# Maxima of four heads on four row tiles at once, from a shared pool of five PSUM banks

**Trace summary.** One profiled execution on the slowest core, in us unless ns is written; L12 is line 12 of the kernel. 1 busy time (PEld: TensorE's weight loads), 2 busy tenths in 40 slices (PEclk: granted clock), 3 DMA queues, 4 the chain that ended last, 5 costly groups with the idle time before them and its releaser, 6 DMA issues.

```text
span 1612.0 us, 33258 instructions
## 1 busy us (share of the span) xinstructions
PE 1496.2 (93%) x11422; PEld 1222.5 (76%) x11422; DVE 938.8 (58%) x1438; ACT 943.2 (59%) x2055; POOL 1075.7 (67%) x917
## 2 busy tenths in 40 slices
PE   4899999999999999999999999999999863999997
PEld 4777777878787877777877777877787643899996
DVE  6556656565656565656665656565665549444443
ACT  5466566666666666666666666666666451555554
POOL 3366867676767676767677767767766661577675
PEclk9999999999999999999999999999999975999999
DMA  7656767676767676767676767676765675577785
GB/s 197 104 90 105 126 110 127 110 127 110 130 112 134 109 133 107 131 110 131 112 131 110 128 111 130 112 129 113 133 113 98 110 244 88 115 146 147 132 147 91
DMA packets 113266, 199.29 MB, mean 124 GB/s; under 512 B 19872, under 2 KB 49152, under 8 KB 112976
## 3 DMA queue, kind: packets, MB, share of 16 engines
q1 hardware_dynamic: 98864, 165.81, 55.7%
q0 software_dynamic: 14240, 31.35, 10.8%
HBM read 64.29 MB, written 38.66 MB: 64 GB/s over the span
## 4 chain that ended last, share of the span: by engine, by line
PE 60%; POOL 21%; issue 9%; DVE 4%; ACT 4%; DMA 1%; POOLq 0%; SPq 0%; ACTq 0%; DVEq 0%
POOL psum_p L512 14%; PE M L345 8%; PE M L346 8%; PE M L347 7%; PE S L1588 7%; PE X L1565 7%; PE O L1604 6%; POOL ctx_l L496 3%; ACT pr L807 2%; POOL x_res L528 2%; PE X L1836 2%; PE X L1834 2%; PE X L1835 2%; PE M L1853 2%; PE M L1855 2%
## 5 line engine op out<-in xcount | busy, mean ns | idle before, releaser
L512 POOL TENSOR_TENSOR psum_p<-psum_p,pr 125x896 f32<-125x896 f32 x254 | 536.1, 2111 | 171.6 <-ACT pr L807 148.2
L1089 DVE TENSOR_REDUCE mx<-X 128x1 f32<-128x752 f32 x448 | 421.2, 940 | 365.0 <-PE X L1565 363.1
L807 ACT ACTIVATE pr<-S 125x448 f32<-125x448 f32 x768 | 394.7, 544 | 212.2 <-PE S L1588 199.1
L1588 PEld LDWEIGHTS S<-qst,kst 128*125 128x125 f32 x1536 | 234.6, 189 | 117.2 <-ACT pr L807 60.2
L1588 PE MATMUL S<-qst,kst 128*125 128x224 f32 x1536 | 286.4, 291 | 31.8 <-ACT pr L807 26.2
L1565 PE MATMUL X<-kh_s,q_own 128*128 128x376 f32 x896 | 242.1, 351 | 5.9 <-DVE mx L1089 5.8
L1604 PE MATMUL O<-pr,v 125*32 125x224 f32 x3072 | 188.3, 364 | 1.7 <-ACT pr L807 1.7
L1565 PEld LDWEIGHTS X<-kh_s,q_own 128*128 128x128 f32 x896 | 146.1, 191 | 43.9 <-issue 34.8
L509 POOL TENSOR_TENSOR psum_p<-pr 125x896 f32<-125x896 f32 x64 | 135.3, 2115 | 64.9 <-ACT pr L807 64.9
L496 POOL TENSOR_TENSOR ctx_l<-ctx_r,ctx_h 128x750 fp32r<-128x750 f32 x48 | 85.3, 1806 | 66.3 <-ACT ctx_h L722 66.3
L345 PE MATMUL M<-ctx_h,wk_h 128*128 128x376 f32 (+1 forms) x384 | 128.8, 335 | 0.2 <-POOL ctx_l L496 0.2
(11 more groups left out here) (242 smaller groups left out, 2947.1 us busy)
## 6 DMA issues: line engine op xcount, KB each, us to landing
kst<-kh_s SPq DMA_DIRECT2D x128, 375.0 KB, 7.8
kst<-kl_s SPq DMA_DIRECT2D x64, 375.0 KB, 10.4
ctx_r<-ctxT SPq DMA_DIRECT2D x48, 375.0 KB, 12.3
qst<-qh_s SPq DMA_DIRECT2D x128, 112.0 KB, 2.8
rows_d<-x_res SPq DMA_DIRECT2D x32, 448.0 KB, 11.1
w_l<-w SPq DMA_DIRECT2D x16, 512.0 KB, 7.5
x_ln<-x SPq DMA_DIRECT2D x17, 448.0 KB, 11.0
qst<-ql_s SPq DMA_DIRECT2D x64, 112.0 KB, 3.0
```

What stands on the lines that cost most here:

```text
L512: pool.tensor_tensor(out=total, in0=total, in1=tiles[half], op=ALU.add).then_inc(sum_step, 1)
L807: act.activation(pr[0:KP, (3 * g + p) % 2, j, :, :], S[0:KP, n % SB, 0:2 * NQ].rearrange("p (i n) -> p i n", i=2), ACT.Exp).then_inc(exp_d ...
L1089: dve.tensor_reduce(mx[:, u:u + 1], X[:, :, 0:HALF[0][1]], AX.XY, ALU.max).then_inc(max_done, 1)
L1588: last = pe.matmul(S[0:KP, n % SB, NQ * h:NQ * (h + 1)], kst[:, i, j, o:o + KP], qst[:, i, j, :], start=True, stop=True)
```

**Old kernel.**

| | before |
|---|---|
| median of 3 runs | 1619.45 us (1619.24 to 1623.16) |
| the profiled execution | 1613.78 us, span 1612.0 us |
| TensorE matmul busy | 1496.2 us (93%) |
| VectorE busy | 938.8 us (58%) |
| ScalarE busy | 943.2 us (59%) |
| GpSimd busy | 1075.7 us (67%) |
| mean granted TensorE clock | 0.974 |
| chain that ended last | PE 60%, POOL 21%, issue 9%, DVE 4%, ACT 4% |

**Task.**

```python
def xattn(x, context, Wq, bq, Wk, bk, Wv, bv, Wo, bo):
    q = x @ Wq.T + bq            # x: (16, 224, 512), layer-normed
    k = context @ Wk.T + bk      # context: (16, 750, 384)
    v = context @ Wv.T + bv
    # 16 heads of 32
    attn = softmax(einsum('bihd,bjhd->bhij', q, k) / sqrt(32))
    return einsum('bhij,bjhd->bihd', attn, v).reshape(B, NQ, 512) @ Wo.T + bo

x = x + xattn(layernorm(x), ctx_768, ...)
x = x + ffn(layernorm(x), ...)   # 8 experts, top 2 by softmax gates, exact gelu
```

**Modification.** The rough scores of a group are now three units instead of seven. q_own holds each head's queries in 32 rows of its own, put there by four DMAs (spread_q) from the high part of the queries, and the keys' projection is laid out head by head, so that each of the four heads has its own 32 rows there too. A unit takes four heads at once, one matmul of 32 rows for each, into banks 0 to 3: X0 and X1 take 112 queries and the first 512 keys, X2 both halves of the queries and the other 238 keys. VectorE reduces a unit in two instructions of two banks each, and joins the parts of the maxima with one more. The two banks X and the three banks M become five banks M that the maxima and all the other uses share by a written plan: a unit waits until the earlier uses of all four banks were read, and another use of a bank waits until the maxima in it were reduced. ScalarE's four masked copies of the queries are gone. The stacking of the keys for the exact scores takes twelve DMAs instead of three, and the orders of all five engines are rewritten. The cut below shows one of the four orders of TensorE and of the sync engine, and the plan's entry for it.

```diff
-SB, MB = 2, 3
+SB, MB = 2, GH + 1
 OS = 5
-XU = GH * NQ // P
+MAXIMA = ("X0", "X1", "X2")
+XU = len(MAXIMA)
+FIRST_KEYS = 512
+OTHER_KEYS = NKV - FIRST_KEYS
...
+def bank_plan():
+
+    order = [("xT0", 0, 0), ("xT1", 0, 1), ("rw", 0, 2)]
     for g in range(-2, GROUPS + LAST):
         t, b = g % NG, g // NG
         if t == 0:
-            order += [("Q", g + 2), ("K0", g + 2), ("K1", g + 2), ("den", g - 1), ("V4", b), ("V5", b),
-                      ("lg0", b - 2), ("lg1", b - 2), ("mT", g + 1)]
+            order += [("X0", g + 1, None), ("K0", g + 2, 4), ("Q", g + 2, 0), ("X1", g + 1, None), ("V4", b, 4),
+                      ("den", g - 1, 1), ("K1", g + 2, 0), ("V5", b, 4), ("X2", g + 1, None), ("lg0", b - 2, 4),
+                      ("lg1", b - 2, 1), ("mT", g + 1, 4)]
...
+    units, ahead, used, reduced = {}, {}, [0] * MB, [0] * MB
+    for kind, n, bank in order:
+        if not 0 <= n < (GROUPS if kind in by_group else B):
+            continue
+        if kind in MAXIMA:
+            ahead[kind, n] = tuple(used[:GH])
+            for k in range(GH):
+                reduced[k] = 2 * (XU * n + MAXIMA.index(kind)) + k // 2 + 1
+        else:
+            units[kind, n] = (bank, used[bank], reduced[bank])
+            used[bank] += 1
+    return units, ahead
+
+
+UNITS, AHEAD = bank_plan()
...
-        q_own = sb("q_own", [P, 2, GH, NQ], F32R)
+        q_own = sb("q_own", [P, 2, NQ], F32R)
...
-        mneg = sb("mneg", [XU, P], F32R)
+        mneg = sb("mneg", [GH * QT, QP], F32R)
...
-        X = es.enter_context(nc.psum_tensor("X", [P, 2, 512], F32))
...
+        def heads_apart(dst, raw, n):
+            if n:
+                return dst[:, :, :], raw.rearrange("p (c n) -> p c n", n=D)
+            return (dst[:, :, :].rearrange("p c (g j d) -> p (c g) j d", j=GH, d=HD),
+                    raw.rearrange("p (a d j) -> p a j d", d=HD, j=GH))
...
-                        sp.dma_start(kst[row:row + HD, i, :, :].bitcast(F32),
-                                     src[:, i, :].bitcast(F32)).then_inc(kst_in[i], 16)
+                        for j in range(GH):
+                            sp.dma_start(kst[row:row + HD, i, j, :].bitcast(F32),
+                                         src[HD * j:HD * (j + 1), i, :].bitcast(F32)).then_inc(kst_in[i], 16)
+
+                def spread_q(g):
+                    if not 0 <= g < GROUPS:
+                        return
+                    i = g % 2
+                    sp.wait_ge(qh_done, g + 1)
+                    if g >= 2:
+                        sp.wait_ge(x_full, XU * (g - 1))
+                    for j in range(GH):
+                        sp.dma_start(q_own[HD * j:HD * (j + 1), i, :].bitcast(F32),
+                                     qh_s[j:P:GH, i, :].bitcast(F32)).then_inc(own_in[i], 16)
 
...
                     t, b = g % NG, g // NG
...
+                    if t == 0:
+                        stack_k(g + 1)
+                        spread_q(g + 2)
+                        if 1 <= b - 1 < B - 1:
+                            load_res(b - 1)
+                        stack_q(g + 1)
+                        put_max(g + 1)
...
-                def q_apart(g):
-                    if g >= GROUPS:
-                        return
-                    act.wait_ge(qh_done, g + 1)
-                    if g >= 2:
-                        act.wait_ge(x_full, XU * (g - 1))
-                    for j in range(GH):
-                        act.activation(q_own[:, g % 2, j, :], qh_s[:, g % 2, :], ACT.Copy,
-                                       scale=own[:, j:j + 1]).then_inc(own_done, 1)
-
...
-                def maximum(g, u):
+                def maximum(g, m):
                     if not 0 <= g < GROUPS:
                         return
-                    if u == 0 and g:
+                    u, pair = m // 2, slice(m % 2 * 2, m % 2 * 2 + 2)
+                    if m == 0 and g:
+                        dve.wait_ge(top_done, g)
+                    dve.wait_ge(x_full, XU * g + u + 1)
+                    if u < QT:
+                        dve.tensor_reduce(mx_first[0:QP, pair, u:u + 1], M[0:QP, pair, 0:FIRST_KEYS], AX.X,
+                                          ALU.max).then_inc(max_done, 1)
+                        return
+                    both = M[0:QP, pair, 0:QT * OTHER_KEYS].rearrange("p j (q n) -> p j q n", q=QT)
+                    dve.tensor_reduce(mx_other[0:QP, pair, :], both, AX.X, ALU.max).then_inc(max_done, 1)
+
+                def top(g):
+                    if not 0 <= g < GROUPS:
+                        return
+                    if g:
                         wait_full(dve, "mT", g - 1)
-                    dve.wait_ge(x_full, XU * g + u + 1)
-                    dve.tensor_reduce(mx[:, u:u + 1], X[:, :, 0:HALF[0][1]], AX.XY, ALU.max).then_inc(max_done, 1)
+                    dve.wait_ge(max_done, 2 * XU * (g + 1))
+                    dve.tensor_tensor(out=mx[0:QP, :], in0=mx_first[0:QP].rearrange("p j q -> p (j q)"),
+                                      in1=mx_other[0:QP].rearrange("p j q -> p (j q)"), op=ALU.max).then_inc(top_done, 1)
 
...
                 def claim(kind, n):
 
-                    bank, count = UNITS[kind, n]
+                    bank, count, reduced = UNITS[kind, n]
                     if count:
                         pe.wait_ge(misc_free[bank], count)
+                    if reduced:
+                        pe.wait_ge(max_done, reduced)
                     return M[:, bank, :], misc_full[bank]
 
...
                 def score_for_max(g, u):
                     if not 0 <= g < GROUPS:
                         return
-                    own_q = q_own[:, g % 2, :, :].rearrange("p j n -> p (j n)")
                     if u == 0:
                         pe.wait_ge(kh_done, 2 * (g + 1))
-                    pe.wait_ge(own_done, GH * g + (P * (u + 1) - 1) // NQ + 1)
+                        pe.wait_ge(own_in[g % 2], 16 * GH * (g // 2 + 1))
+                    for bank, count in enumerate(AHEAD[MAXIMA[u], g]):
+                        if count:
+                            pe.wait_ge(misc_free[bank], count)
                     if g or u:
-                        pe.wait_ge(max_done, XU * g + u)
-                    for i, (off, w) in enumerate(HALF):
-                        last = pe.matmul(X[:, i, 0:w], own_q[:, P * u:P * (u + 1)],
-                                         kh_s[:, g % 2, off:off + w], start=True, stop=True)
+                        pe.wait_ge(max_done, 2 * (XU * g + u))
+                    parts = ((u, 0, 0, FIRST_KEYS),)
+                    if u == QT:
+                        parts = [(qt, qt * OTHER_KEYS, FIRST_KEYS, OTHER_KEYS) for qt in range(QT)]
+                    for qt, at, off, w in parts:
+                        for j in range(GH):
+                            head = slice(HD * j, HD * (j + 1))
+                            last = pe.matmul(M[0:QP, j, at:at + w], q_own[head, g % 2, QP * qt:QP * (qt + 1)],
+                                             kh_s[head, g % 2, off:off + w], start=True, stop=True)
                     last.then_inc(x_full, 1)
 
                 def transpose_max(g):
                     if not 0 <= g < GROUPS:
                         return
                     out, full = claim("mT", g)
-                    pe.wait_ge(max_done, XU * (g + 1))
-                    pe.transpose(out[0:XU, 0:P], mx[:, :], id_s[:, :]).then_inc(full, 1)
+                    pe.wait_ge(top_done, g + 1)
+                    pe.transpose(out[0:GH * QT, 0:QP], mx[0:QP, :], id_s[0:QP, 0:QP]).then_inc(full, 1)
 
...
                 def first(g, b):
                     score_for_max(g + 1, 0)
+                    project_k(g + 2, 0)
                     project_q(g + 2)
-                    project_k(g + 2, 0)
-                    score_for_max(g + 1, 1)
-                    values(g - 1, 2)
                     score(g, 0)
                     score(g, 1)
-                    score_for_max(g + 1, 2)
+                    values(g - 1, 2)
+                    score_for_max(g + 1, 1)
+                    project_v(b, 4, 0)
+                    score(g, 2)
+                    score(g, 3)
+                    project_v(b, 4, 1)
+                    score(g, 4)
+                    denominators(g - 1)
+                    score(g, 5)
                     project_k(g + 2, 1)
-                    score_for_max(g + 1, 3)
-                    score(g, 2)
-                    denominators(g - 1)
-                    project_v(b, 4, 0)
-                    score_for_max(g + 1, 4)
-                    score(g, 3)
-                    score(g, 4)
-                    project_v(b, 4, 1)
                     project_v(b, 5, 0)
-                    score(g, 5)
-                    project_v(b, 5, 1)
-                    score_for_max(g + 1, 5)
                     score(g, 6)
                     score(g, 7)
+                    project_v(b, 5, 1)
+                    score_for_max(g + 1, 2)
```

(164 more changed lines are left out.)

196 lines of the change are left out of this document (91 added, 105 removed).

**Estimate beforehand.** The prediction took TensorE to bound the steady stretch. From 1619 us it took off 93 us for cheaper maxima and added 16 us for bank waits: 1542 us, between 1500 and 1605, with chance 0.82 of faster.

**Effect.** New time over old: 0.9769, so faster.

The changed kernel takes 1583.21 us (median of 4 runs, 1581.17 to 1585.29) beside 1621.31 us for the kernel before on the same chip: a ratio of 0.9769 (95% interval 0.9754 to 0.9784), 38 us faster. The profiled execution has a span of 1580.8 us, 31 us less than the one of the kernel before, which was itself faster than all of that kernel's timed runs. The forecast was 1542 us: right in direction, but half of its 77 us came.

A forecast was written before the change was run, and what follows sets the result against it.

The forecast's parts named there:

- the engine to save on was TensorE: Steady stretch: everything waits for TensorE, busy 389 of 400 us at full clock; the change acts on it.
- VectorE, ScalarE and the sync engine had room for what was added: Per group: VectorE near 13 of 18 us, queue engine's issues 7 to 20, some 12 us; ScalarE loses four copies.
- the size of that saving: Maxima on TensorE: 0.95 us a group instead of 2.4, saving about 1.5 us, 93 us over 64 groups.
- seven old units: Maxima before the change: each unit of two matmuls holds TensorE 0.34 us, so 2.4 us a group.
- four row tiles run at once: Maxima matmuls on four 32-row parts of the array: four at once would cost 0.7 us a group; 0.95 was taken.
- The pace borrowed from the values' column tiles: Sixteen column-tiled matmuls of the values follow each other at 60 ns; taken as about 0.95 us for the maxima's sixteen.
- TensorE at full clock: Steady stretch: TensorE busy 389 of 400 us at full clock; the sum has no term for a lower clock.
- The term for waiting: Maxima need four of five banks cleared at once, tying TensorE to evictions: 0.25 us a group, 16 us.
- The strongest way to end slower: Row tiles do not overlap (2.8 us, not 2.4), bank waits add 0.6: together 64 us, 1683 us; slower overall 0.13.

**Why half of the forecast gain came.**

The forecast was 1542 us, a gain of 77 us; the changed kernel took 1583.2 us, and 38 us were gained. **The main cause of the measured outcome** is the row tiles' saving on TensorE, the engine that bounds the attention. With the row tiles alone undone, all other parts of the change kept, the kernel took 1671.1 us against 1583.2, and against 1621 before the change. That the engine to save on was TensorE, and that VectorE, ScalarE and the sync engine had room for what was added, was argued rightly: in the changed kernel TensorE is busy 383.6 of the 400 us from 700, VectorE 287.7 and ScalarE 225.4, and the sync engine's issues take 287.

**The step that failed is the size of that saving.** The prediction let the sixteen matmuls of a group cost 0.95 us, by the pace of column-tiled matmuls, in place of 2.4 us for the seven old units. The saving of 1.5 us a group, 93 us in all, came out as 0.88 to 0.98 us of busy time, 56 to 63 us. Five things were in the estimate, and they fared differently:

- That four row tiles run at once was right. With every unit's matmuls issued twice, a second set of four times 512 columns added 0.24 us, as long as one such matmul alone, and the second eight of 238 added 0.23. By columns alone the three units would cost about 0.72 us.
- What was left out is a price for each unit. A unit holds TensorE 0.41 to 0.43 us, so 0.18 us beyond its columns, and the whole-row matmuls next to it step slower: 0.20 us where 0.11 is usual ahead of it, 0.27 where 0.17 is usual behind it. With 0.42 for each of three units and about 0.1 on either side where a whole-row matmul is the neighbour, a group pays about 1.6 us in place of 0.95. The Trainium skill, "TensorEngine Tiling (Array Packing)", section "Key Properties", says that a change of the tiling mode drains the engine. That agrees with the longer steps beside a unit in this trace, 0.20 in place of 0.11 us and 0.27 in place of 0.17, and with the doubled units, where more columns did not raise the fixed price. A block of values next to a unit, in column tiles and so in another mode as well, takes 0.89 us as elsewhere; what a change costs there is not seen apart.
- The pace borrowed from the values' column tiles (0.96 us for sixteen) gave no price for entering and leaving: those run in blocks of sixteen, and the sixteen here come in three units.
- The seven old units were put too low. The 0.34 us was read from one of them. In the kernel before, a unit holds TensorE 0.35 us ahead of the exact scores and 0.51 ahead of a block of values, and 0.39 on average from 100 to 1150 us (up to the start of the next matmul, where TensorE did not idle), so that seven hold it about 2.75 us. That alone would make the saving larger: 2.75 - 1.6, or 1.1 us.
- The sum took TensorE at full clock. From 100 to 1190 us the kernel before never left 2.4 GHz; the changed one ran at 1.2 GHz in six stretches of 3.4 us, where a matmul of the key projection follows the one before it after 0.31 us in place of 0.17. By these steps each stretch costs about 1.6 us, all six about 9 us or 0.17 us a group, an estimate. It brings the 1.1 us near the 0.88 to 0.98 that were measured.

**The term for waiting had about the right amount for the wrong reason.** The prediction charged 0.25 us a group, 16 us, for the five shared banks, of which the maxima need four free at once. TensorE's idle time did rise, by 0.25 to 0.36 us a group from 0.52. But its longest wait is for the join of the two parts of the maxima, an elementwise maximum of eight values a row with both operands in SBUF. It takes 0.17 us in the 31 groups where it starts while no addition of GpSimd is running, and up to 2.08 us in the 33 where it starts while one, of 2.11 us, is; it then ends with that addition, at 775.18 us beside 775.16 in one group. The maxima's transposition stands directly behind it, and TensorE stood still for 1.56 us there.

Two runs show both sides of that. With the join written as a reduction, with one operand in SBUF, it took at most 0.173 us beside the same additions, and the kernel 1551.2 us, 32 us less. With the join as it was and four of the five additions of a group cut to 32 elements a row, it took 0.168 us in the median group, and more only in three groups, beside another addition of GpSimd. So the join was held only where both met, the second operand in SBUF and a long instruction on GpSimd. The Trainium skill, "SBUF — State Buffer", section "Who interferes with whom", states it as a rule: a VectorE instruction with two SBUF inputs contends with a GpSimd instruction that reads SBUF, by an exclusive lock on ports that the two share, while a reduction on trn2 never contends. The trace agrees on both, with 2.08 us for the join, and 0.173 us for the reduction at most.

The banks themselves cost little: in the run with the reduction TensorE was busy 393 of 400 us, idle 0.3 us a group, less than the 0.53 before the change. So with the join out of the way TensorE is better supplied than before, by about 0.2 us a group or 12 us. In the sum the shortfall is mostly the saving's, 56 to 63 us in place of 93. The idling took back 16 to 23 us where 16 were charged: the held join's 32 us, less those 12 or so, which were not forecast.

The strongest way to end slower, four row tiles that do not overlap, did not come: they do.

With the short additions the kernel took 1525.9 us, 25 us below the one with the reduction in the join. Most of that is found: the wait for the denominators is gone as well (5.4 us in 800), and TensorE was at 1.2 GHz for 13.7 us in place of 41.0 between 50 and 1190 us, some 12 us by the steps above. What stays open is why the clock falls, and so whether the additions have to do with it, and why the part behind the attention took 6 us longer in the profiled execution of the changed kernel.

**What to carry to other kernels.**

Price a tiled block of matmuls by two numbers: its columns at the pace of one tile, and a fixed price for each entry and exit. By these numbers few long blocks are better than many short ones, which was not tried here. Before putting a small elementwise instruction on a path that TensorE waits for, look at which of its operands lie in SBUF and what GpSimd runs beside it; here a reduction was not held, nor was kl_s, the low part of the keys, which takes one large operand from PSUM and one from SBUF. From 300 to 1100 us of the changed kernel it took at most 0.613 us in the 39 cases where it started while an addition ran, and 0.611 in the other 45. An idle time of the forecast size is no proof of the forecast reason: the row with the releaser tells which it is.

**What the runs showed of the hardware that was not expected.**

The join, of eight values a row, took up to 2.08 us, twelve times its own 0.17 us, without any wait showing before it: in the trace the time is in the instruction's duration, not in the idle time ahead of it.

The DMA engines were less busy although more was moved. The keys' stacking went from three DMAs of 375 KB to twelve of 93.8 KB a group. From 700 to 1100 us, the hardware queue's packets, MB and share of the 16 engines, before and after:

```profile
q1 hardware_dynamic: 26263, 47.91, 67.1%
```

```profile
q1 hardware_dynamic: 33936, 51.62, 47.6%
```

TensorE waited for no DMA in this stretch before, so this gave no time here; which part of the change did it was not tried.

TensorE's granted clock fell from 2.4 to 1.2 GHz for 3.4 us at a time between 100 and 1190 us: never in the kernel before, six times in the changed one, nine times with the reduction in the join, four times with the short additions. One of the six begins at 777.2 us, 2 us behind the longest wait for the join; the stretch (clock in the third column from the end) and the key projection at either clock:

```profile
777.00:782.00 5.00, 5.00 (x23) 5.00 (x24) 2.96 (x3) 0.82 (x2) 3.57 (x2) 0.66 0.58 173
```

```profile
778.59 0.52 PE L370 MATMUL M<-ctx_h,wk_h 128*128 128x376 f32 x1
778.91 0.52 PE L371 MATMUL M<-ctx_l,wk_h 128*128 128x376 f32 x1
...
781.04 0.33 PE L370 MATMUL M<-ctx_h,wk_h 128*128 128x374 f32 x1
781.21 0.34 PE L371 MATMUL M<-ctx_l,wk_h 128*128 128x374 f32 x1
```

Three of the six begin behind such a wait, three do not. With the reduction in the join there is no such wait, and the clock falls at 737.7 us behind 10 us at full clock in which TensorE was busy for 9.84:

```profile
727.00:737.00 10.00, 9.84 (x97) 7.88 (x93) 6.08 (x11) 6.00 (x15) 6.23 (x4) 1.00 0.38 104
737.00:742.00 5.00, 5.00 (x27) 4.79 (x24) 2.81 (x3) 1.21 (x3) 4.86 (x4) 0.66 0.39 95
```

So the wait alone is not what lowers it; what does was not traced.
